# Four reorderings in an attention and 2:4-sparse feed-forward kernel: the warming products, chunk 0's low parts, chunk 7's norm, the last turn's selections

### Which function is being tuned?

```python
q = x @ Wq
gate = softmax(x @ Wg)
for i in range(3):
    k, v = x @ Wk[i], x @ Wv[i]
    w = sigmoid(decay_logits[i]) ** expn * causal
    blended += gate[..., i:i+1] * ((q @ k.T * w) @ v)
x = layernorm(x + blended @ Wo * out_scale)
h = silu(x @ w_gate) * (x @ w_up)
h = h * (two largest |h| of every four)
x = layernorm(x + h @ w_down)
```

### Which lines change?

Ten products of zeros become eight, and the transpose of the decay powers moves from before chunk 0's q and key products into them. On VectorE the low parts of chunk 0's x come before the copy of the powers; chunk 1's second low part goes behind chunk 0's blend; the first norm's two tiles go ahead of chunk 1's q and first-key low part. On ScalarE Wo's high part goes ahead of the gate weights', and the first norm ahead of chunk 1's other keys' high part. The addition of epsilon to a variance goes from GpSimd to VectorE, in the first norm and the last. In chunk 7's first norm ScalarE takes three tiles and GpSimd one, instead of two each. In the last turn selections go ahead of products with `up`, the matching high parts move on ScalarE, and the norms of tiles 0 and 1 go ahead of the moments of tiles 2 and 3.

```diff
 first_stats (GpSimd)
-                pool.wait_ge(ssq1_done, NT)
+                pool.wait_ge(moment_step, 1)
                 pool.nop(nofuse=True)
-                pool.tensor_scalar(rstd1[:], meanvar[:, :, 1], EPS, None, ALU.add).then_inc(rstd1_step, 1)
-                pool.wait_ge(rstd1_step, 1)
-                pool.tensor_tensor(rstd1[:], rstd1[:], mhalf[:], ALU.pow).then_inc(rstd1_step, 1)
+                pool.tensor_tensor(rstd1[:], ssq1[:], mhalf[:], ALU.pow).then_inc(rstd1_step, 2)
 turn (GpSimd), turn (ScalarE)
-                norm1(c + 1)
+                norm1(c + 1, POOL_TILES if c < CHUNKS - 2 else (3,))
-                norm1(n)
+                norm1(n, ACT_TILES if turn_more else (0, 1, 2))
 end (GpSimd)
-                pool.tensor_scalar(end_rstd[:, tiles], meanvar[:, tiles, 1], EPS, None, ALU.add).then_inc(end_step, 1)
-                pool.wait_ge(end_step, 2 * step + 1)
-                pool.tensor_tensor(end_rstd[:, tiles], end_rstd[:, tiles], mhalf[:, tiles], ALU.pow).then_inc(end_step, 1)
+                pool.tensor_tensor(end_rstd[:, tiles], end_var[:, tiles], mhalf[:, tiles], ALU.pow).then_inc(end_step, 1)
 last_turn (ScalarE)
                 magnitude(c, 0, 0)
+                hs_high(p, 1, 0)
                 silu(c, 0, 1)
-                hs_high(p, 1, 0)
+                hs_high(p, 1, 1)
                 magnitude(c, 0, 1)
                 silu(c, 0, 2)
-                hs_high(p, 1, 1)
...
-                silu(c, 1, 3)
                 magnitude(c, 1, 2)
                 hs_high(c, 0, 0)
+                silu(c, 1, 3)
+                hs_high(c, 0, 1)
                 magnitude(c, 1, 3)
-                hs_high(c, 0, 1)
 head (ScalarE)
-            gate_up_high(0, 0)
             act.wait_ge(scaled_wo, 1)
             high(wo_h[:], wo_s, whi_wo)
+            gate_up_high(0, 0)
...
             qk_high(1, 0, ps_g)
-            qk_high(1, 1, ps_g)
             first_norm(0)
             first_norm(1)
+            qk_high(1, 1, ps_g)
 first_mean, end_moment (VectorE)
+                dve.tensor_scalar(ssq1[:], meanvar[:, :, 1], EPS, None, ALU.add).then_inc(moment_step, 1)
...
+                dve.wait_ge(end_mean, t + 1)
+                dve.tensor_scalar(end_var[:, t:t + 1], meanvar[:, t, 1:2], EPS, None, ALU.add).then_inc(end_var_ready, 1)
 last_turn (VectorE)
+                select(p, 1, 0)
                 times_up(c, 0, 0)
-                select(p, 1, 0)
+                select(p, 1, 1)
                 times_up(c, 0, 1)
-                select(p, 1, 1)
                 hs_low(p, 1, 0)
+                hs_low(p, 1, 1)
                 times_up(c, 0, 2)
-                hs_low(p, 1, 1)
...
                 select(c, 0, 0)
+                select(c, 0, 1)
                 times_up(c, 1, 3)
-                select(c, 0, 1)
...
                 end_moment(c, 1)
+                end_norm(c, 0)
+                end_norm(c, 1)
                 end_moment(c, 2)
-                end_norm(c, 0)
                 end_moment(c, 3)
-                end_norm(c, 1)
 head (VectorE)
+            xT_low(0, (0,))
             dve.wait_ge(powers_turned, 1)
             dve.tensor_copy(power_rows[:], ps_a[0][0:NK * (NG + 1), 0:P]).then_inc(power_rows_ready, 1)
-            xT_low(0, (0,))
...
-            xT_low(1, (0,))
             gate(0, 0)
             first_blend(0)
-            xT_low(1, (1,))
+            xT_low(1, (0,))
             gate(0, 1, ps_a[0])
...
             bl_low(0)
+            xT_low(1, (1,))
...
             first_mean()
+            first_norm((2, 3))
             qk_low(1, 0, ps_g)
-            first_norm((2, 3))
             qk_low(1, 1, ps_g)
 head (TensorE)
-            keep_awake(10, ps_y[0])
-            pe.wait_ge(ident_step, 2)
-            pe.wait_ge(dpow_ready, 1)
-            pe.transpose(ps_a[0][0:NK * (NG + 1), 0:P], dpow[:].rearrange("p k j -> p (k j)"),
-                         ident[:]).then_inc(powers_turned, 1)
+            keep_awake(8, ps_y[0])
             first_qk()
 first_qk (TensorE)
                     pe.matmul(bank[:], wqk_h[:, 0, cols], xT_h[:, 0], start=True, stop=False)
+                pe.wait_ge(ident_step, 2)
+                pe.wait_ge(dpow_ready, 1)
+                pe.transpose(ps_a[0][0:NK * (NG + 1), 0:P], dpow[:].rearrange("p k j -> p (k j)"),
+                             ident[:]).then_inc(powers_turned, 1)
                 pe.wait_ge(wlo_qk, 1)
```

More of the change, by code:

```diff
@@ L126, in seq_postln_kernel @@
         meanvar = sb("meanvar", [P, NT, 2], F32)
-        end_rstd = sb("end_rstd", [P, NT], F32)
+        end_rstd, end_var = sb("end_rstd", [P, NT], F32), sb("end_var", [P, NT], F32)
         early = sb("early", [NK, 8], F32)
@@ L151, in seq_postln_kernel @@
         end_moments, end_mean, end_step = sem("end_moments"), sem("end_mean"), sem("end_step")
+        end_var_ready = sem("end_var_ready")
         moment_step, early_done = sem("moment_step"), sem("early_done")
@@ L352, in first_stats @@
             def first_stats():
-                pool.wait_ge(ssq1_done, NT)
+                pool.wait_ge(moment_step, 1)
                 pool.nop(nofuse=True)
-                pool.tensor_scalar(rstd1[:], meanvar[:, :, 1], EPS, None, ALU.add).then_inc(rstd1_step, 1)
-                pool.wait_ge(rstd1_step, 1)
-                pool.tensor_tensor(rstd1[:], rstd1[:], mhalf[:], ALU.pow).then_inc(rstd1_step, 1)
+                pool.tensor_tensor(rstd1[:], ssq1[:], mhalf[:], ALU.pow).then_inc(rstd1_step, 2)
                 pool.wait_ge(rstd1_step, 2)
-                pool.wait_ge(moment_step, 1)
+                pool.wait_ge(moment_step, 2)
                 pool.tensor_tensor(shift1[:], nmean1[:], rstd1[:], ALU.mult).then_inc(first_shift, 1)
@@ L365, in low_gate_up, with norm1 @@
                                    ALU.subtract).then_inc(wlo_pool, 1)
-            def norm1(n):
+            def norm1(n, tiles=POOL_TILES):
                 pool.wait_ge(shift1_ready, n)
@@ L371, in norm1 @@
                 pool.nop(nofuse=True)
-                for t in POOL_TILES:
+                for t in tiles:
                     pool.tensor_scalar(x1[n % 3][:, t], xin[n % 2][:, t], rstd1[:, t:t + 1], shift1[:, t:t + 1],
@@ L412, in _ @@
             norm2(CHUNKS - 2, POOL_TILES)
-            for step, tiles in enumerate((slice(0, 2), slice(2, 3), slice(3, 4))):
-                pool.wait_ge(end_mean, tiles.stop)
+            for tiles in (slice(0, 2), slice(2, 3), slice(3, 4)):
+                pool.wait_ge(end_var_ready, tiles.stop)
                 pool.nop(nofuse=True)
-                pool.tensor_scalar(end_rstd[:, tiles], meanvar[:, tiles, 1], EPS, None, ALU.add).then_inc(end_step, 1)
-                pool.wait_ge(end_step, 2 * step + 1)
-                pool.tensor_tensor(end_rstd[:, tiles], end_rstd[:, tiles], mhalf[:, tiles], ALU.pow).then_inc(end_step, 1)
+                pool.tensor_tensor(end_rstd[:, tiles], end_var[:, tiles], mhalf[:, tiles], ALU.pow).then_inc(end_step, 1)
         @block.scalar
@@ L516, in squares1, with norm1 @@
                 squares(n - 1, xin[n % 2], nmean1, nmean1_ready, ssq1, ssq1_done, tiles)
-            def norm1(n):
+            def norm1(n, tiles=ACT_TILES):
                 if n >= 3:
                     act.wait_ge(y_stored[n % 3], n // 3 * 16)
-                normalise(n - 1, xin[n % 2], rstd1, shift1, shift1_ready, x1[n % 3], x1_ready, ACT_TILES)
+                normalise(n - 1, xin[n % 2], rstd1, shift1, shift1_ready, x1[n % 3], x1_ready, tiles)
             def squares2(c, tiles=range(NT), part=0):
@@ L748, in first_norm @@
                 dve.wait_ge(rstd1_step, 2)
-                dve.wait_ge(moment_step, 1)
+                dve.wait_ge(moment_step, 2)
                 for t in tiles:
@@ L926, in end_moment @@
                 dve.bn_aggr(meanvar[:, t], moments[:, t]).then_inc(end_mean, 1)
+                dve.wait_ge(end_mean, t + 1)
+                dve.tensor_scalar(end_var[:, t:t + 1], meanvar[:, t, 1:2], EPS, None, ALU.add).then_inc(end_var_ready, 1)
             def end_norm(c, t):
                 dve.wait_ge(end_mean, t + 1)
-                dve.wait_ge(end_step, 2 * max(t, 1))
+                dve.wait_ge(end_step, max(t, 1))
                 dve.tensor_scalar(x1[c % 3][:, t], ends[t][:, 0:V], meanvar[:, t, 0:1], end_rstd[:, t:t + 1],
@@ L1109, in first_qk @@
                     pe.matmul(bank[:], wqk_l[:, 0, cols], xT_h[:, 0], start=False, stop=False)
+                pe.wait_ge(xT_lo, 1)
+                for bank, cols in both_banks:
+                    pe.matmul(bank[:], wqk_h[:, 0, cols], xT_l[:, 0], start=False, stop=False)
                 pe.wait_ge(whi_qk, 2)
@@ L1113, in first_qk @@
                     pe.matmul(bank[:], wqk_h[:, 1, cols], xT_h[:, 1], start=False, stop=False)
-                pe.wait_ge(xT_lo, 1)
-                for bank, cols in both_banks:
-                    pe.matmul(bank[:], wqk_h[:, 0, cols], xT_l[:, 0], start=False, stop=False)
                 for bank, cols in both_banks:
```

(3 more changed lines are left out.)

### What does the profiler show before the change?

How to read it: one execution, slowest core, us unless ns; L and a number is a source line. 1 busy time by engine, 2 the same in 40 slices (tenths; PEclk the granted TensorE clock), 3 DMA queues, 4 the chain that set the end, 5 groups by cost and what they waited for, 6 DMA issues and landing times.

```text
span 407.6 us, 6626 instructions
## 1 busy us (share of the span) xinstructions
PE 397.9 (98%) x2499; PEld 351.7 (86%) x2499; DVE 325.3 (80%) x568; ACT 195.4 (48%) x403; POOL 143.3 (35%) x197
## 2 busy tenths in 40 slices
PE   8989999999999999999999999999999999999994
PEld 5968888899888988989888898989988898878893
DVE  4964799968978687867979679796887868969896
ACT  4655356422845156360673408542383515634542
POOL 2338204041642336241470426405164233620015
PEclk9999999999999999999999999999999999999998
DMA  4982032600045000730009000360005100010003
GB/s 126 353 243 75 2 103 40 191 2 2 2 115 170 2 0 2 185 100 1 2 11 248 26 2 0 68 167 2 0 2 125 56 2 1 2 51 0 2 0 103
DMA packets 19377, 26.31 MB, mean 65 GB/s; under 512 B 1801, under 2 KB 14994, under 8 KB 19346
## 3 DMA queue, kind: packets, MB, share of 16 engines
q1 hardware_dynamic: 19058, 25.77, 22.4%
q10 hardware_dynamic: 288, 0.13, 0.1%
HBM read 12.52 MB, written 4.20 MB: 41 GB/s over the span
## 4 chain that ended last, share of the span: by engine, by line
PE 87%; DVE 5%; DMA 2%; ACT 2%; POOL 2%; issue 1%; SPq 1%; POOLq 0%; DVEq 0%; ACTq 0%
PE ps_g L1081 8%; PE ps_g L1083 7%; PE ps_g L1082 7%; PE ps_u L1081 7%; PE ps_u L1083 7%; PE ps_u L1082 7%; PE ps_y L1233 6%; PE ps_y L1235 6%; PE ps_y L1234 6%; PE ps_a L1148 4%; PE ps_a L1082 3%; PE ps_a L1083 3%; PE ps_a L1081 3%; PE ps_a L1165 2%; PE ps_a L1166 2%; PE ps_a L1087 2%
## 5 line engine op out<-in xcount | busy, mean ns | idle before, releaser
L481 ACT ACTIVATE sil_all<-ps_g 128x512 f32<-128x512 f32 x64 | 37.9, 593 | 110.6 <-PE ps_g L1083 110.5
L788 DVE TENSOR_TENSOR h_all<-sil_all,ps_u 128x512 f32<-128x512 f32 x64 | 43.7, 683 | 32.2 <-PE ps_u L1083 27.9
L1233 PE MATMUL ps_y<-wd_h,hs_h 128*128 128x256 f32 x224 | 64.5, 288 | 0.1
L1235 PE MATMUL ps_y<-wd_h,hs_l 128*128 128x256 f32 x224 | 62.5, 279 | 0.0
L1234 PE MATMUL ps_y<-wd_l,hs_h 128*128 128x256 f32 x224 | 62.4, 279 | 0.0
L487 ACT ACTIVATE habs<-h_all 128x512 f32<-128x512 f32 x64 | 40.1, 627 | 31.6 <-DVE h_all L788 28.3
L1081 PE MATMUL ps_g<-x1T_h,wgu_h 128*128 128x512 f32 x128 | 51.7, 404 | 0.0
L1081 PE MATMUL ps_u<-x1T_h,wgu_h 128*128 128x512 f32 x128 | 51.5, 402 | 0.0
L1082 PE MATMUL ps_g<-x1T_l,wgu_h 128*128 128x512 f32 x128 | 50.5, 395 | 0.0
L1083 PE MATMUL ps_g<-x1T_h,wgu_l 128*128 128x512 f32 x128 | 50.5, 395 | 0.0
L1083 PE MATMUL ps_u<-x1T_h,wgu_l 128*128 128x512 f32 x128 | 50.5, 395 | 0.0
(11 more groups left out here) (243 smaller groups left out, 987.3 us busy)
## 6 DMA issues: line engine op xcount, KB each, us to landing
xT_in<-in_x_t SPq DMA_DIRECT2D x16, 256.0 KB, 4.8
xin<-in_x SPq DMA_DIRECT2D x8, 512.0 KB, 5.3
qdup<-qk SPq DMA_DIRECT2D x14, 256.0 KB, 3.5
kst<-k SPq DMA_DIRECT2D x28, 128.0 KB, 2.8
out_y<-x SPq DMA_DIRECT2D x7, 512.0 KB, 3.6
h_all<-in_w_gu SPq DMA_DIRECT2D x4, 512.0 KB, 7.3
kst<-qk SPq DMA_DIRECT2D x14, 128.0 KB, 3.8
x<-in_w_down SPq DMA_DIRECT2D x1, 512.0 KB, 9.8
```

The costliest lines, as they stand in the source:

```text
L481: act.activation(sil[m % 2], ps_g[m % 2][:], ACT.Silu).then_inc(sil_ready, 1)
L788: dve.tensor_tensor(h[g][:, m], sil[m % 2], ps_u[m % 2][:], ALU.mult).then_inc(h_ready, 1)
L1233: pe.matmul(dst, hs_h[g][:, m, cols], wd_h[:, g, j], start=opens, stop=False, skip_group_check=True)
L1235: mm = pe.matmul(dst, hs_l[g][:, m, cols], wd_h[:, g, j], start=False, stop=closes, skip_group_check=True)
```

### What were the times without the change?

| | before |
|---|---|
| time, median of 3 runs | 409.46 us (409.18 to 410.49) |
| the profiled execution: its time, its span | 409.73 us, 407.6 us |
| TensorE products (PE) busy | 397.9 us, 98% |
| VectorE (DVE) busy | 325.3 us, 80% |
| ScalarE (ACT) busy | 195.4 us, 48% |
| GpSimd (POOL) busy | 143.3 us, 35% |
| mean granted TensorE clock | 0.997 of full |

### What happened to the run time?

The edit cost 0.93% of the run time.

The changed kernel takes 413.88 us, the median of 16 executions, against 409.79 us for the kernel before (16 executions): a ratio of 1.0093, interval 1.0079 to 1.0107. It is slower by 4.1 us, and its executions are not alike.

| | executions | time | granted clock |
|---|---|---|---|
| before, beside the first experiments | 13 | 409.2 to 410.3 us | 0.997 to 1.000 |
| after, clock as before | 4 | 411.5 to 411.8 us | 0.996 to 0.997 |
| after, clock lower | 10 | 413.0 to 414.7 us | 0.992 to 0.994 |
| after, clock lower still | 2 | 415.2 and 415.5 us | 0.989 |

A forecast was written before the change was run, and what follows sets the result against it. TensorE, busy for 98% of the span, was taken as the bound, with time won or lost only in the head, chunk 7's norm and the end: 1.7 - 0.4 - 0.4 + 0.9 = 1.8 us slower, 411.3 us, range 409.9 to 412.6.

The forecast's parts named there:

- The late copies: Head: copies of chunk 1's q and first keys begin 2 us later, at about 28.6 us, costing about 1.7 us net.
- TensorE, full until chunk 7, gives none of it back: Between head and chunk 7: TensorE waits almost nowhere from 34 to 358 us, so the head's 1.7 us stays lost.
- Fewer warming products: Head: shorter warming and chunk 0's reordered splits bring the first norm about 0.3 us forward.
- Chunk 7's norm and the last turn: Chunk 7's norm loses its 0.42 us wait for GpSimd; selections fill VectorE's 0.97 us wait in the last turn, winning 0.4 us.
- The end: Behind the last product: moments of tiles 2 and 3 run behind two norms, moving the last norm back about 0.9 us.

The follow-up runs named there:

- the first experiments: Changed kernel with the pair of lines put back, 409.96 us; changed kernel with ten warming products, 414.74 us; kernel before with that pair alone reordered, 414.12 us.

### Why was the prediction wrong in size and right in sign?

The forecast was slower, 411.3 us; measured were 413.88 us. The main cause is one pair of lines: VectorE writes the low part of chunk 1's q and first key behind its two tiles of the first norm, so the copies of q and keys begin 1.9 us later and TensorE stands still for them twice, 0.8 and 1.3 us; in 12 of 16 executions its mean granted clock is lower besides, and they take some 2 us more. With those lines alone back in their old order the changed kernel took 409.96 us, as the kernel before (409.76 us); with that pair alone reordered the kernel before took 414.12 us.

- **The late copies.** Forecast: they begin at 28.6 us, TensorE waits for the last of them, ahead of the second head's scores, and that costs 1.7 us net. Measured: 28.43 us, and 1.88 us. This step held, though there were two waits in place of one, the first of them ahead of the first head's scores, and the norm came 0.48 us earlier instead of 0.3.
- **"TensorE, full until chunk 7, gives none of it back."** Here the prediction failed. It is true that nothing was given back, but the step charged the waits at their own length and left TensorE's speed behind them alone. When the changed kernel was run with ten products of zeros at the start, as before, TensorE was busy in a traced execution for 0.98 us of the 3 us around the waits; then its granted clock was 0.50 (1.2 GHz) from 37 to about 40.4 us, products of one form started 0.43 us apart instead of 0.23, and about 1.7 us of work was lost. With the pair of lines alone reordered in the kernel before, a traced execution lost 1.7 us in the same way. That term was missing from the sum, and the range ended at 412.6 us, below all 12 executions whose clock was lower (413.0 us and more). The four executions whose clock held took 411.5 to 411.8 us, close to the forecast. That the clock falls because TensorE stands idle is likely and not settled: with products of zeros in the waits 3 of 12 executions had the lower clock, and a fourth was slow enough to have had it. The Trainium skill, on the page "TensorE: Matmul & The Clock Gate", in "Part 1: The HAM clock gate", says that the throttled state is the default and that activity releases it, with 1.2 and 2.4 GHz as its two levels. By that rule the waits could have been given a price beyond their length. On the two levels these traces agree: the granted clock was 1.00 or 0.50, with values between only in stretches that hold a change from one to the other.
- **Fewer warming products.** They were not the reason for the lower clock: with ten again the changed kernel took 414.74 us, and all four of its executions had the lower clock.
- **Chunk 7's norm and the last turn.** Forecast: 0.4 us won by each. Measured in the trace of the changed kernel: 0.55 and 0.58 us, with a wait for ScalarE's silu left in the last turn, as forecast.
- **The end.** Forecast: the last norm 0.9 us later, since the moments of tiles 2 and 3 stand behind two norms. Measured in that trace: 1.13 us, and 0.3 us more behind it, which the forecast did not have.

In the sum the terms that were priced come to 1.88 - 0.55 - 0.58 + 1.13 + 0.3 = 2.2 us, where 1.8 were forecast. The other 2 us of the median go with the lower clock. Without the pair of lines, the end eats what chunk 7's norm and the last turn win (1.13 + 0.3 - 0.55 - 0.58 = 0.3 us lost by the trace of the changed kernel): 409.96 against 409.76 us, no difference that can be told (ratio interval 0.9999 to 1.0033).

### What carries over to other kernels?

An engine that writes what a DMA will carry on should do so before work that waits for someone else: here 0.68 us of VectorE's work stood behind 1.12 us of waiting and 0.99 us of norm, and moved a chain of eight copies, and TensorE behind it, by 1.88 us. Where TensorE is the bound, price a new wait in it twice, once for its length and once for the clock it may cost. Look at the span and the granted clock of every execution, since a single trace may be one of those in which the clock held. Filling such waits with products that nobody reads kept the clock more often here, in 8 or 9 of 12 executions against 5 of 24, but the waits still cost their time: the best execution with filled waits took 411.7 us, against 409.8 us for the kernel before.

### What did the runs show of the hardware?

The clock can fall in some executions of one and the same kernel and hold in others: of the changed kernel's 16 executions 4 had a mean of 0.996 or more, 10 had 0.992 to 0.994 and 2 had 0.989. Two traces with nearly the same idle time show both. In the changed kernel TensorE waited 0.83 and 1.25 us, and the granted clock stayed at 1.00; in the changed kernel with ten products of zeros at the start it waited 0.84 and 1.21 us, with 0.65 us of products between, and the clock was 0.50 at once behind the second wait. In the kernel before with the pair of lines reordered, waits of 0.84 and 1.86 us came first and the clock fell 1.5 us after TensorE had resumed. A single wait of 2.9 us, in the changed kernel with the pair put back, left it at 1.00.

The products of zeros at the start don't take the same time in each execution either. Ten of them took 4.41 us in the trace of the kernel before and 3.68 us in that of the same kernel with the pair of lines reordered, and the first gate weights were issued at 10.83 and at 10.20 us.
